# A transformer layer on eight cores: another order of projection groups, transposes and ScalarE work in the normalization stage

## The edit

The units of key blocks k2 and k3 (eight units) move from beside tiles 12 to 15 to beside the own tiles. `tile_at` is given as a list: two units between tiles up to tile 8, then one or two up to tile 16, three up to tile 21, then two. The transposes of the quantized tiles come before units 30, 33, ..., 51. ScalarE evicts a tile before it normalizes the next, evicts units before it takes the root and the quantized tile, issues loads of tiles up to 18 one tile earlier, and does the quantized tiles one iteration later. The small statistics buffers have three slots instead of two. VectorE takes the statistics of tile i + 2 before the rounding of tile i. The queries' first weights are loaded in four parts, behind the landing of tiles 18 to 21, instead of whole behind tile 17.

```diff
 ORDER0 = [0, 1, 2, 3]
-for _b in range(4):
-    for _s in range(4):
-        ORDER0 += [8 * _b + 4 + _s, 8 * _b + 8 + _s]
+ORDER0 += [u for _s in range(4) for u in (4 + _s, 8 + _s)]
+ORDER0 += [u for _s in range(4) for u in (12 + _s, (16, 18, 24, 26)[_s], (17, 19, 25, 27)[_s])]
+ORDER0 += [u for _s in range(4) for u in ((20, 22, 28, 30)[_s], 32 + _s, (21, 23, 29, 31)[_s])]
 ORDER0 += range(36, UNIT0)
+SPILL0 = sorted(range(UNIT0 // 4), key=lambda b: ORDER0.index(4 * b + 3))
 def tile_at(i):
-    return max(0, 2 * i - 4)
+    return (0, 0, 0, 2, 4, 6, 8, 10, 12, 13, 15, 16, 18, 19, 21, 22, 24, 27, 30, 33, 36, 39, 41, 43)[i]
 def quantized_at(i):
-    return tile_at(i + 2) if i < 22 else (44, 47)[i - 22]
+    return 30 + 3 * (i - OT0)
@@ project
+                    elif (kind, g) == ("q", 0):
+                        e.wait_ge(s_w[base], 64)
@@ statistics, scales, rounding, normalize, roots: slots
-                rg = i % 2
+                rg = i % 3
@@ VectorE's loop
                 if i + 1 < CT:
                     scales(i + 1)
+                if i + 2 < CT:
+                    statistics(i + 2)
                 if i >= OT0:
                     rounding(i)
-                if i + 2 < CT:
-                    statistics(i + 2)
@@ ScalarE's loop
             for i in range(CT):
-                if i == 2:
+                if i >= 2:
                     evict_xn(i)
+                if 2 <= i <= 6:
+                    roots(i + 1)
+                if i + 1 < CT:
                     normalize(i + 1)
-                else:
-                    if i + 1 < CT:
-                        normalize(i + 1)
+                if i < 2:
                     evict_xn(i)
                 while u < evicted_after(i):
                     evict(u)
                     u += 1
+                if i == 0:
+                    e.wait_ge(s_xn, 1)
+                    load_x(3)
+                if i + 1 < OT0:
+                    e.wait_ge(s_xn, i + 2)
+                    load_x(i + 4)
+                if i == 0 or 6 <= i < CT - 2:
+                    roots(i + 2)
+                if i >= OT0 + 2:
+                    evict_xq(i - 2)
                 if i > OT0:
-                    evict_xq(i - 1)
-                if i >= OT0:
-                    quantized(i)
-                if i + 3 < CT:
+                    quantized(i - 1)
+                if OT0 <= i < CT - 3:
                     e.wait_ge(s_xn, i + 1)
-                    if i >= OT0:
-                        e.wait_ge(s_xc, i - OT0 + 1)
+                    e.wait_ge(s_xc, i - OT0 + 1)
                     load_x(i + 3)
-                if i + 2 < CT:
-                    roots(i + 2)
@@ SyncE's loop
-                while b < UNIT0 // 4 and ORDER0.index(4 * b + 3) < evicted_after(i):
-                    spill(b)
+                while b < UNIT0 // 4 and ORDER0.index(4 * SPILL0[b] + 3) < evicted_after(i):
+                    spill(SPILL0[b])
                     b += 1
-                if i > OT0:
-                    store_xq(i - 1)
+                if i >= OT0 + 2:
+                    store_xq(i - 2)
@@ GpSimd
-            e.wait_ge(s_x[2], 16 * 6)
-            load_quarter("q", 0)
+            for c in range(4):
+                i = 18 + c
+                e.wait_ge(s_x[i % 3], 16 * (i // 3 + 1))
+                e.dma_start(out=AR[:, WX + c * 2048:WX + (c + 1) * 2048],
+                            in_=wq[0, :, c * 2048:(c + 1) * 2048]).then_inc(s_w[WX], 16)
```

More of the change, by code:

```diff
@@ L255, in build_program @@
         IDN = sb("IDN", [128, 128], BF16)
-        bn6 = sb("bn6", [128, 2 * 24], F32)
-        bn2 = sb("bn2", [128, 2 * 2], F32)
-        cols = sb("cols", [128, 2 * 10], F32)
+        bn6 = sb("bn6", [128, 3 * 24], F32)
+        bn2 = sb("bn2", [128, 3 * 2], F32)
+        cols = sb("cols", [128, 3 * 10], F32)
         scol = sb("scol", [128, 8], F32)
@@ L934, in normalize @@
             def normalize(i):
-                c0, n0 = (i % 2) * 10, xnb_col(i % 2)
+                c0, n0 = (i % 3) * 10, xnb_col(i % 2)
                 e.wait_ge(s_nb, i + 1)
@@ L942, in roots @@
             def roots(i):
-                c0 = (i % 2) * 10
+                c0 = (i % 3) * 10
                 sd = cols[:, c0 + 2:c0 + (3 if i < OT0 else 4)]
@@ L998, in _ @@
                     u += 1
+                if i == 0:
[8 more added lines that the diff above has]
+                    evict_xq(i - 2)
                 if i > OT0:
-                    evict_xq(i - 1)
-                if i >= OT0:
-                    quantized(i)
-                if i + 3 < CT:
+                    quantized(i - 1)
+                if OT0 <= i < CT - 3:
                     e.wait_ge(s_xn, i + 1)
-                    if i >= OT0:
-                        e.wait_ge(s_xc, i - OT0 + 1)
+                    e.wait_ge(s_xc, i - OT0 + 1)
                     load_x(i + 3)
-                if i + 2 < CT:
-                    roots(i + 2)
+            evict_xq(CT - 2)
+            quantized(CT - 1)
+            while u < quantized_at(CT - 1):
+                evict(u)
+                u += 1
             evict_xq(CT - 1)
@@ L1133, in _ @@
             for i in range(CT):
-                while b < UNIT0 // 4 and ORDER0.index(4 * b + 3) < evicted_after(i):
-                    spill(b)
+                while b < UNIT0 // 4 and ORDER0.index(4 * SPILL0[b] + 3) < evicted_after(i):
+                    spill(SPILL0[b])
                     b += 1
-                if i > OT0:
-                    store_xq(i - 1)
+                if i >= OT0 + 2:
+                    store_xq(i - 2)
+            store_xq(CT - 2)
             store_xq(CT - 1)
```

## The program it belongs to

```
xn  = layernorm(x)
s   = attention(xn @ Wq, xn @ Wk, xn @ Wv, causal, window 2048) @ Wo
r   = (xn - mean(xn)) / sqrt(var(xn) + 1e-8)
xq  = round(127 * r / max|r|) / (127 / max|r|)
g   = silu(xq @ sign(Wg).T);  u = xq @ sign(Wu).T
out = x + s * silu((g * u) @ sign(Wd).T)
```

## The kernel as it stood

| what | before |
|---|---|
| runs, median us | 2608.29 |
| profiled execution, us; its span | 2608.41; 2606.9 |
| spans of the cores, us | 2598.8 to 2606.9 |
| PE busy over the span | 2544.0 us (98%) |
| DVE, ACT, POOL busy | 1284.6, 1201.9, 373.2 us |
| PE busy from 0 to 320 us | 266.3 us |
| PE busy from 150 to 240 us | 67.9 us |

### Its profile

How to read it: one execution, slowest core, us unless ns; L and a number is a source line. 1 busy time by engine, 2 the same in 40 slices (tenths; PEclk the granted TensorE clock), 3 DMA queues, 4 the chain that set the end, 5 groups by cost and what they waited for, 6 DMA issues and landing times.

```text
span 2606.9 us, 39244 instructions; the slowest of 8 cores (2598.8 to 2606.9 us)
## 1 busy us (share of the span) xinstructions
PE 2544.0 (98%) x14368; PEld 1284.7 (49%) x14368; DVE 1284.6 (49%) x2114; ACT 1201.9 (46%) x1127; POOL 373.2 (14%) x451
## 2 busy tenths in 40 slices
PE   5979999999999999999999999999999999999999
PEld 2534455555555555555555544444444444444444
DVE  3355355555655655566666423667667660101011
ACT  4657344444444444557776401544545543333231
POOL 0000000000000000000000000555554551000000
PEclk9989999999999999999999999999999999999999
DMA  8553613222331315522432567656566568877581
GB/s 202 164 138 129 177 57 89 87 64 82 98 89 29 101 58 130 148 78 53 93 84 54 131 114 146 113 86 111 104 114 112 99 120 207 175 151 141 110 171 48
DMA packets 114379, 290.46 MB, mean 111 GB/s; under 512 B 10896, under 2 KB 52368, under 8 KB 109584
## 3 DMA queue, kind: packets, MB, share of 16 engines
q0 software_dynamic: 38000, 163.60, 34.1%
q1 hardware_dynamic: 72736, 99.18, 12.2%
q10 hardware_dynamic: 3456, 25.17, 3.0%
HBM read 358.68 MB, written 63.44 MB: 162 GB/s over the span
## 4 chain that ended last, share of the span: by engine, by line
PE 94%; DMA 2%; DVE 1%; issue 1%; ACT 1%; ACTq 0%; DVEq 0%; SPq 0%
PE sc L550 13%; PE pa L393 12%; PE sc L617 11%; PE pa L389 10%; PE pa L487 5%; PE pa L504 5%; PE pav L423 5%; PE pa L550 5%; PE sc L416 5%; PE pav L466 4%; PE pa L617 4%; PE sc L526 3%; PE pav L550 3%; PE sc L393 2%; PE sc L389 2%; PE pav L617 2%
## 5 line engine op out<-in xcount | busy, mean ns | idle before, releaser
L1037 ACT ACTIVATE AR<-AR 128x2048 f16<-128x2048 bf16 (+1 forms) x192 | 360.1, 1906 | 288.4 <-DMA AR<-wd 197.9
L1030 ACT COPY AR<-pav 128x1024 bf16<-128x1024 bf16 x190 | 192.3, 1012 | 440.7 <-PE pav L423 440.7
L393 PE MATMUL pa<-AR 128*128 128x512 bf16 x1536 | 366.3, 379 | 0.0
L550 PE MATMUL sc<-AR 128*128 128x512 f16 x1552 | 341.3, 379 | 0.0
L742 DVE CUSTOM_DVE_ANT_0 sc<-sc,MASK 128x1920 f32<-128x1920 f32 x128 | 277.1, 2165 | 126.4 <-PE sc L416 124.6
L617 PE MATMUL sc<-AR 128*128 128x512 bf16 x1280 | 286.5, 379 | 0.0
L389 PE MATMUL pa<-AR 128*128 128x512 bf16 x1152 | 274.5, 379 | 0.0
L1021 ACT ACTIVATE AR<-sc,smx 128x2176 bf16<-128x2176 f32 x128 | 266.1, 2079 | 4.4 <-DVE smx L745 4.0
L550 PEld LDWEIGHTS sc<-AR 128*128 128x128 f16 x1552 | 151.7, 98 | 183.3
L924 DVE TENSOR_TENSOR AR<-AR,SIL 128x512 f32<-128x512 f32 x32 | 22.0, 686 | 396.3 <-ACT SIL L1110 396.3
L393 PEld LDWEIGHTS pa<-AR 128*128 128x128 bf16 x1536 | 140.0, 98 | 136.4
(11 more groups left out here) (120 smaller groups left out, 2919.1 us busy)
## 6 DMA issues: line engine op xcount, KB each, us to landing
AR<-wg POOLq DMA_DIRECT2D x64, 512.0 KB, 5.3
AR<-wu POOLq DMA_DIRECT2D x64, 512.0 KB, 6.2
AR<-wd POOLq DMA_DIRECT2D x64, 512.0 KB, 6.8
AR<-x_tm ACTq DMA_DIRECT2D x16, 1024.0 KB, 6.4
d_v<-AR SPq DMA_DIRECT2D x24, 512.0 KB, 3.0
d_k<-AR SPq DMA_DIRECT2D x24, 512.0 KB, 6.1
AR<-d_k POOLq DMA_DIRECT2D x16, 768.0 KB, 6.0
AR<-d_v POOLq DMA_DIRECT2D x16, 768.0 KB, 7.3
```

Source lines behind the costliest of these rows:

```text
L393: mm = e.matmul(bank, AR[:, w0:w0 + 128], tokens(0, b if kind == "k" else 4 + b, k), start=(k == 0), stop=(k == DC - 1))
L550: mm = e.matmul(BANK[m % 8], f16(w0 + k * 128, 128), a[:, k], start=(k == 0), stop=(k == 7))
L1037: e.sign(out, AR[:, w0:w0 + 2048]).then_inc(s_sign, 1)
```

## Expected

TensorE was taken as busy 98% of the span, with ScalarE bounding 150 to 240 us. Gains of 8 us there and 5 at the start, less 3 between tiles 8 and 16, gave 2598 us; expected 2597, range 2582 to 2610.

## Measured

The edit cost 0.51% of the run time.

| what | before | after |
|---|---|---|
| ratio of the runs compared, 95% interval | | 1.0051 [1.0033, 1.007] |
| median, us; before: of all 22 runs; after: of the four with every core's clock above 0.99 | 2608.44 | 2611.8 (2609.4 to 2612.1) |
| profiled execution, us; its span | 2608.41; 2606.9 | 2612.08; 2610.5 |
| median span of the cores of each die | 2602.0, 2602.7 | 2608.2, 2607.6 |
| PE busy from 60 to 150 us; from 150 to 240 us | 89.3; 67.9 | 84.5; 70.2 |

The kernel became slower by a little. In eight of the twelve runs behind the ratio two to six cores kept a mean clock of 0.984 to 0.987 and the run took 12 to 21 us more than the other four, for a cause that stays open, so the ratio holds more than the 3.4 us (2611.8 less 2608.44) that the traces explain; the medians given for the other kernels are of all their runs, at most 1 us above those of their undisturbed runs.

A forecast was written before the change was run, and what follows sets the result against it.

The forecast's parts named there:

- ScalarE's wait of 12 us in the kernel before comes from a spill beside the load of the queries' weights, and loading them later removes it.: From 150 to 240 us: ScalarE stood 12.06 us for a spill sharing DMA engines with the queries' weights; 28 us would nearly vanish.
- Earlier loads at the start bring 5 us.: At the start: tile 5 loaded about 6 us earlier removes most of 4.29 us idle and a slow unit; 5 us gained.
- One unit between two tiles costs 3 us between tiles 8 and 16.: Between tiles 8 and 16: eviction and normalization (4.2 us) exceed one unit's 3.45 us; four times 0.8, 3 us lost.
- Quantized tiles wait 1.6 us each, 7 us in all, and two spills met directly cost 13 us with the clock.: At own tiles: quantized tiles come late, 7 us; k3 after k2 and k4 after k3 meet spills in one buffer, 13 us.
- Those are the waits that come in: 28 - 20 = 8 us are won.: From 150 to 240 us: 28 us of idle and slow work nearly vanish, two new waits take 20; 8 us gained.
- What a gap shows is what it costs.: Unstated assumption throughout the sum: TensorE's idle time at a gap counts in full as time won or lost; no size given.
- The parts of the weights are a gain wherever they stand.: Unstated assumption about the queries' weights loaded in four parts: they gain in any order of the units; no size given.

## Looking back

### Why the prediction was wrong

It said 2597 us, 2582 to 2610; the kernel took 2611.8 us, against 2608.44 before. The main cause, shown by runs: the new order has ScalarE wait for the spill of a key block that it has just evicted, and with two units of another block put between (nothing else changed) the kernel took 2602.7 us, 9 us less. This cost was in the forecast. What was not is the order at the end of the stage, which holds back the queries' last spill and leaves TensorE idle before the next stage: with that mended as well the kernel took 2594.85 us.

- *ScalarE's wait of 12 us in the kernel before comes from a spill beside the load of the queries' weights, and loading them later removes it.* Right, but half of the picture: the load of tile 18, beside the same weights, took 17.59 us against 18 us of the spill, and on the slowest core the chain that ends TensorE's gap of 11.23 us goes through that load. On the kernel before, the four later parts alone brought 12.5 us (2595.84 us). So most of what the whole change could win lay in this one part; whether cutting the load or starting it later does it stays open.
- *Earlier loads at the start bring 5 us.* Right in kind, too small: at the transposes of tile 5 the changed kernel is 8.5 us ahead.
- *One unit between two tiles costs 3 us between tiles 8 and 16.* Right: the lead falls from 7.1 us at tile 8 to 3.6 at tile 16. Between tiles 5 and 8 another 1.4 us had gone, in a wait for a spill of values (4.24 us of ScalarE, 1.24 of TensorE) which was not forecast.
- *Quantized tiles wait 1.6 us each, 7 us in all, and two spills met directly cost 13 us with the clock.* Right in the sum of 20 us: the two gaps are 13.8 us, the slow work behind them 4.5, and two other quantized tiles wait 1.21 and 0.56 us. The first spill landed in 8.36 us and made a gap of 9.38 us, the second in 2.90 us and made one of 4.38 us, with the clock granted at 0.52 in the stretch from 170 to 180 us, mostly the lower of its two levels, and transposes in 1.87 instead of 1.05 us. Placing the blocks apart gave back only 9 us: with the spills out of the way, TensorE waited for four quantized tiles 1.2 to 2.5 us each, three of which follow in ScalarE's order on the root of a tile just loaded.
- *Those are the waits that come in: 28 - 20 = 8 us are won.* This is the step that failed. From tile 16 on, the changed kernel did not win 8 us but lost 6.0 (from 3.6 us ahead to 2.4 behind at the first scores). Three waits had no term in the sum. Tile 23 was normalized 3.81 us late, since VectorE holds its scales behind a rounding, and two units instead of three stand before it. ScalarE waited 7.52 us for the transposes of quantized tile 22 with four units not evicted, so all four banks were full and TensorE idled 4.50 us and then ran three units in 12.21 instead of 10.36 us. The first scores waited 2.04 us for the queries. Along the timeline these are 3.8 + 4.5 + 1.9 + 2.0 = 12.2 us; added to 2597 they give 2609 us, near the 2611.8. That is where the time went, and not what each wait is worth when it is removed: the first was never removed by itself, and of the second the next point tells.
- *What a gap shows is what it costs.* The prediction used this silently, and it doesn't hold at the end of the stage. With the gap of 4.50 us removed alone, the next stage began 6.7 us earlier and the first scores waited 9.37 instead of 2.04 us: 2611.91 us, nothing won. The limit there was a chain: a store of a quantized tile in 14.60 us beside a load of 4 MB of weights (that the load stretches it is argued, not tested), then the copies of the next tile, the eviction of the queries' last unit, its spill in 9.35 us, the load in 6.68 us. With the key blocks apart as well and the last key block's spill ahead of the last store the kernel took 2601.39 us, with 7.36 us of idle time before the scores; with that unit evicted and spilled ahead of the last quantized tile too, 2594.85 us.
- *The parts of the weights are a gain wherever they stand.* Also silent, and wrong. In the changed kernel, loading the weights whole again cost nothing (2609.99 us): a wait of ScalarE of 8.38 us for another spill came in, with 2.63 us on TensorE, and the wait of 8.56 us fell to 3.09, since the third part had been issued 0.7 us before that spill, which landed in 8.36 us, and in 2.89 us without it.

The mended change (2594.85 us) and the weights' parts alone on the old order (2595.84 us) are one microsecond apart. And the new order without the parts took 2609.99 us against 2607.84 us of the kernel before in the same series of runs. So the new order of units, tiles and ScalarE is by itself worth next to nothing here: in the mended kernel it has traded two gaps of 4.6 us in the old order for more of 1.2 to 3.8 us.

### What to carry to other kernels

Where a staging buffer is shared by parity, give the last unit of a block and the first of the next block of that parity a distance of at least one landing of the store (2.9 to 8.6 us here, one to three units of 3.45 us), and keep large loads away from that store and from the loads that the next work waits for. Sum the waits of the engine that serves everybody in its program order to the very end of the stage and over its edge, into what the next stage loads; a gap removed ahead of a load that will not come sooner only lengthens the wait for it, as the 6.7 us did here. When a change has several parts, price each one on the kernel before: one of them may carry all the gain and the others take it back.

### What the runs showed of the hardware that was not expected

A store of 512 KB took 2.6 us (a quantized tile) or 2.9 us (a block) at best, 8.4 us right behind a part of 1 MB of the weights, and beside a load of 4 MB (2 MB as written) issued about 3 us earlier 14.3 to 14.6 us (a quantized tile) and 18 us (a key block). The load of a tile (1 MB) beside the same weights took 17.59 us, against a median of 5.3 in this stage. That a large load of another queue goes with small transfers three to six times as long, and not with half as much again, had not been expected.

In the slowest cores' timelines from 140 to 290 us the granted clock fell behind every gap of TensorE of 3.7 us or more and came back within one unit or two (4.78 us, then 3.4). Behind gaps of up to 1.83 us nothing ran slow. In between both were seen: the transposes took 1.05 us behind 2.52 us of idle time and 1.58 behind 2.59, and behind a gap of 1.95 us the first transposes kept 1.05 us but the three units after them took 11.67 instead of 10.52 us.
